# Moving twelve of sixteen gated products to GpSimd, and the value steps to the head of the stage

## The edit

The gated products of units 0 to 11 are issued on GpSimd ahead of its look-up products; units 12 to 15 stay on VectorE. The scaled values (`v_sc`) take the space of `x_in` and `y`, the turned values (`vT`) that of `hot_p`, both of which lay in the score buffer `sc` before. The value steps move: scaling from `f` 13 and 16 to `f` 0 and 3, ahead of the selection of those steps; turning from 14 and 20 to 1 and 5; raising from 16 and 22 to 3 and 8. VectorE's wait for `gates_taken` moves from `f` 0 to `f` 12 (`sums_from`), and a wait for `delta_psum` comes at `f` 19. The load of `x_in` waits for the turned values of its group. What is left out of the diff below are the declarations of semaphores and one assertion.

```diff
--- before.py
+++ after.py
@@ -50,6 +50,7 @@
 SIDE = 2
 UNIT = 2
 UNITS = LOW // UNIT
+POOL_UNITS = 12
 ROWS = GTILES * QH
 HITS = 2 * TOPK
 LOOKUPS = ROWS * TOPK // HITS
@@ -58,7 +59,7 @@
 KEYS_PER_CHUNK, SUMS_PER_CHUNK = 14, 16
 
 
-VALUES_AT, SCALE_AT, TURN_AT, RAISE_AT = 0, (13, 16), (14, 20), (16, 22)
+VALUES_AT, SCALE_AT, TURN_AT, RAISE_AT = 0, (0, 3), (1, 5), (3, 8)
 NORM_AT, EXP_AT, CODES_AT = 29, 21, 29
 
 
@@ -165,8 +166,6 @@
         silu = chunks[:, 0:GTILES, :]
         fqT = chunks[:, 0:QH // 2, :]
         sc = sb("sc", [P, GTILES, QH, 2, KEYS])
-        v_sc = sc[:, 0, :, :, :].rearrange("p h s k -> p (h s) k")
-        vT = sc[:, 1, :, :, :].rearrange("p h s k -> p h (s k)")
         best = sb("best", [P, ROWS, 2, 16])
         best_at = sb("best_at", [P, ROWS, 2, 16], U32)
         cand = sb("cand", [P, ROWS, CAND])
@@ -194,8 +193,12 @@
         at_f = hot_w[:, :, :, :, :, :].rearrange("p a b v f t -> p (a b v f t)")[:, 0:4 * ROWS * TOPK].bitcast(F32).rearrange(
             "p (r s k) -> p r s k", s=2, k=TOPK)
         xg = sb("xg", [P, NC, GT])
-        x_in = sb("x_in", [P, GTILES, E])
-        y = sb("y", [P, GTILES, E])
+        xy = sb("xy", [P, 2, GTILES, E])
+        x_in = xy[:, 0, :, :]
+        y = xy[:, 1, :, :]
+        v_sc = xy[:, :, :, :].rearrange("p a j e -> p (a j e)").rearrange("p (n d) -> p n d", d=D)
+        vT = hot_p[:, :, :, :, :].rearrange("p a v n t -> p (a v n t)").bitcast(F32).rearrange(
+            "p (j k t) -> p j k t", j=GTILES, k=PAIRS)
 
 
         x_loaded = [sem(f"x_loaded{q}") for q in range(4)]
...
@@ -299,7 +305,7 @@
             sp.wait_ge(attn_ready, 1)
             with sp.Fori(0, GROUPS) as g:
 
-                sp.wait_ge(y_ready, g * GTILES)
+                sp.wait_ge(vT_psum, g * GTILES + GTILES)
                 sp.dma_start(x_in[:, :, :], x_groups[bass.ds(g, 1), :, :, :].rearrange("g p j d -> p (g j) d")
                              ).then_inc(xin_loaded, 16)
                 sp.wait_ge(y_ready, g * GTILES + GTILES)
@@ -355,11 +361,22 @@
                         ALU.mult).then_inc(hit_coded, 1)
 
 
+            def gated_products(g):
+                pool.wait_ge(gates_taken, g * SUBS + SUBS)
+                for s in range(POOL_UNITS):
+                    pool.wait_ge(gelu_done, g * UNITS + s + 1)
+                    if s >= 2:
+                        pool.wait_ge(mixed, g * UNITS + s - 1)
+                    nc.gpsimd.tensor_tensor(gated[:, s % 2, :, :], act_h[:, s % 2, :, :], gates[:, s * UNIT:s * UNIT + UNIT, :],
+                                            ALU.mult).then_inc(gated_by_pool, 1)
+
             candidate_codes(0)
             group_input(0)
             with pool.Fori(0, GROUPS - 1) as g:
+                gated_products(g)
                 candidate_codes(g + 1)
                 group_input(g + 1)
+            gated_products(GROUPS - 1)
 
 
         @block.scalar
@@ -463,14 +480,14 @@
 
             def take_values(g, j):
                 act.wait_ge(vT_psum, g * GTILES + j + 1)
-                if j:
-                    act.wait_ge(delta_psum, g * GTILES + j)
-                nc.scalar.copy(vT[:, :, :], pair[j][:, :].rearrange("p (k t) -> p k t", k=PAIRS)).then_inc(vT_taken, 1)
+                nc.scalar.copy(vT[:, j, :, :], pair[j][:, :].rearrange("p (k t) -> p k t", k=PAIRS)).then_inc(vT_taken, 1)
 
             def gelu(g, s):
                 act.wait_ge(h_psum, g * UNITS + s + 1)
-                if s >= 2:
-                    act.wait_ge(gated_ready, g * UNITS + s - 1)
+                if s >= 2 + POOL_UNITS:
+                    act.wait_ge(gated_ready, g * (UNITS - POOL_UNITS) + s - 1 - POOL_UNITS)
+                elif s >= 2:
+                    act.wait_ge(gated_by_pool, g * POOL_UNITS + s - 1)
                 nc.scalar.activation(act_h[:, s % 2, :, :], pair[2][:, s % 2 * 512:s % 2 * 512 + UNIT * GT]
                                      .rearrange("p (k t) -> p k t", t=GT), ACT.Gelu).then_inc(gelu_done, 1)
 
...
@@ -786,6 +803,8 @@
                 dve.wait_ge(v_psum, g * GTILES + j + 1)
                 if j:
                     dve.wait_ge(vT_psum, g * GTILES + j)
+                else:
+                    dve.wait_ge(y_stored, g * 16)
                 nc.vector.tensor_tensor(v_sc[:, :, :], pair[j][:, :].rearrange("p (n d) -> p n d", d=D),
                                         attn[:, bass.ds(g * GTILES + j, 1), :].rearrange("p o (n u) -> p (o n) u", u=1)
                                         .broadcast_to([P, HEADS, D]), ALU.mult).then_inc(v_scaled, 1)
@@ -793,7 +812,6 @@
             def normalised(g):
 
                 dve.wait_ge(xin_loaded, g * 16 + 16)
-                dve.wait_ge(y_stored, g * 16)
                 for j in range(GTILES):
                     t = bass.ds(g * GTILES + j, 1)
                     nc.vector.tensor_scalar(y[:, j, :], x_in[:, j, :], moments[:, t, 0], rstd[:, t],
@@ -816,22 +834,25 @@
 
             def turn(g, follows):
                 for f in range(LOW):
+                    if f in SCALE_AT:
+                        scale_values(g, SCALE_AT.index(f))
                     if follows and f == 0:
                         select(g + 1, f)
 
-                    if f == 0:
-                        dve.wait_ge(gates_taken, g * SUBS + SUBS)
-                    if f % UNIT == 0:
+                    if f % UNIT == 0 and f >= POOL_UNITS * UNIT:
                         s = f // UNIT
                         dve.wait_ge(gelu_done, g * UNITS + s + 1)
-                        if s >= 2:
-                            dve.wait_ge(mixed, g * UNITS + s - 1)
+                        dve.wait_ge(mixed, g * UNITS + s - 1)
                         nc.vector.tensor_tensor(gated[:, s % 2, :, :], act_h[:, s % 2, :, :], gates[:, f:f + UNIT, :], ALU.mult
                                                 ).then_inc(gated_ready, 1)
-                    if f in SCALE_AT:
-                        scale_values(g, SCALE_AT.index(f))
                     if f == NORM_AT:
                         normalised(g)
+                    if f == sums_from:
+                        dve.wait_ge(gates_taken, g * SUBS + SUBS)
+                        dve.sem_inc(sums_begun, 1)
+                    if follows and f == codes_from + 1:
+                        dve.wait_ge(delta_psum, g * GTILES + GTILES)
+                        dve.sem_inc(look_begun, 1)
                     if follows and f > 0:
                         select(g + 1, f)
                 if follows:
@@ -1006,7 +1027,10 @@
                 last.then_inc(h_psum, 1)
 
             def mix(g, s, follows):
-                pe.wait_ge(gated_ready, g * UNITS + s + 1)
+                if s < POOL_UNITS:
+                    pe.wait_ge(gated_by_pool, g * POOL_UNITS + s + 1)
+                else:
+                    pe.wait_ge(gated_ready, g * (UNITS - POOL_UNITS) + s + 1 - POOL_UNITS)
                 if s == 0:
                     pe.wait_ge(y_ready, g * GTILES)
                     if follows:
@@ -1047,7 +1071,7 @@
                 if part == 0:
                     pe.wait_ge(vT_taken, g * GTILES + j + 1)
                 for k in (2 * part, 2 * part + 1):
-                    last = nc.tensor.matmul(pair[3][:, j * 512 + E:j * 512 + 2 * E], vT[:, k, :], wvu_sb[:, k, :],
+                    last = nc.tensor.matmul(pair[3][:, j * 512 + E:j * 512 + 2 * E], vT[:, j, k, :], wvu_sb[:, k, :],
                                             start=False, stop=False)
                 if part == 3:
                     last.then_inc(delta_psum, 1)
```

More of the change, by code:

```diff
@@ L232, in build @@
         pick_begun = sem("pick_begun")
+        sums_begun = sem("sums_begun")
+        look_begun = sem("look_begun")
         hit_ready = sem("hit_ready")
@@ L247, in build @@
         gated_ready = sem("gated_ready")
+        gated_by_pool = sem("gated_by_pool")
         mixed = sem("mixed")
@@ L748, in select @@
                                             ALU.mult).then_inc(sel_ready, 1)
-            assert 2 * KEYS_PER_CHUNK <= 2 * ROWS and SUMS_PER_CHUNK <= ROWS and sums_from < SCALE_AT[0]
+            assert 2 * KEYS_PER_CHUNK <= 2 * ROWS and SUMS_PER_CHUNK <= ROWS
             assert codes_from < EXP_AT <= picked_from and picked_from + 2 <= CODES_AT
```

## The program it belongs to

```python
x = inputs                                   # (4, 1024, 256)
xn = layernorm(x)
# attention: scores of K and Q, triu, softmax; only its diagonal is used
v_down = einsum('nbss,nbsd->nbsd', attn, xn @ WV_down)
s = xn + mean_over_heads(v_down @ WV_up)
# experts: product keys
q1, q2 = halves of (xn @ Wq + bq)            # 8 heads x 2 x 32
v1, i1 = top_k(q1 @ K1.T, 10); v2, i2 = top_k(q2 @ K2.T, 10)
vals, best = top_k(v1[:, None] + v2[None, :], 10); expert = i1 * 64 + i2
h = gelu(xn . W_down[expert]) * softmax(vals)
f = sum over the picked experts of h * W_up[expert]
out = x + s * silu(f)
```

## Baseline

| what | value |
|---|---|
| time, median of 3 runs | 2944.29 us (2939.49 to 2946.34) |
| profiled execution, its own time | 2945.7 us |
| profiled execution, span | 2943.9 us |
| PE (TensorE matmul) busy | 2343.7 us, 80% |
| DVE (VectorE) busy | 2450.5 us, 83% |
| ACT (ScalarE) busy | 1359.2 us, 46% |
| POOL (GpSimd) busy | 246.0 us, 8% |
| gated products on DVE (L829) | 256 of mean 776 ns, 198.5 us |
| look-up products on POOL (L351) | 128 of mean 1700 ns, 217.6 us |

### Its profile

The page is one execution under the profiler, slowest core; times in us unless marked ns, Lnnn a source line. Parts: engine busy times, 40 slices in busy tenths (PEclk is TensorE's granted clock), DMA queues, the critical chain, the costliest instruction groups (busy, mean ns, idle before and its releaser), DMA issues.

```text
span 2943.9 us, 53787 instructions
## 1 busy us (share of the span) xinstructions
PE 2343.7 (80%) x16736; PEld 1596.9 (54%) x16736; DVE 2450.5 (83%) x10804; ACT 1359.2 (46%) x2231; POOL 246.0 (8%) x254
## 2 busy tenths in 40 slices
PE   4878877878787248888878888888888988888879
PEld 2333333333332137676666776666666767667667
DVE  4777777777777789999999999998999989989982
ACT  3877778777788231332323413323234133232331
POOL 0000000000000011010010110100101101011010
PEclk9899889898999669889999998898999988989979
DMA  5000000000010000000000000000000000000000
GB/s 154 5 1 4 4 1 4 1 5 4 1 61 1 4 1 1 10 8 2 9 8 2 9 1 9 8 2 9 8 3 9 1 9 8 2 9 3 7 8 4
DMA packets 36412, 29.63 MB, mean 10 GB/s; under 512 B 22256, under 2 KB 35568, under 8 KB 35824
## 3 DMA queue, kind: packets, MB, share of 16 engines
q1 hardware_dynamic: 36080, 25.73, 2.8%
HBM read 21.53 MB, written 4.19 MB: 9 GB/s over the span
## 4 chain that ended last, share of the span: by engine, by line
DVE 41%; PE 33%; issue 12%; ACT 7%; DVEq 5%; DMA 1%; ACTq 0%; SPq 0%; POOL 0%; POOLq 0%
PE pair L1004 8%; PE pair L1016 7%; DVE hot_p L776 5%; PE pair L895 5%; DVE hot_w L780 5%; PE pair L922 3%; DVE sc L668 3%; DVE best_at L672 3%; DVEq L611 3%; DVE chunks L829 3%; PE pair L1050 3%; ACT sign L405 3%; PE pair L991 2%; DVE best L670 2%; DVE best_at L666 2%
## 5 line engine op out<-in xcount | busy, mean ns | idle before, releaser
L1016 PE MATMUL pair<-wup_sb,chunks 128*128 128x256 f32 x2048 | 511.1, 394 | 124.0 <-DVE chunks L829 91.2
L474 ACT ACTIVATE chunks<-pair 128x512 f32<-128x512 f32 x256 | 152.8, 597 | 963.0 <-PE pair L1004 962.8
L1016 PEld LDWEIGHTS pair<-wup_sb,chunks 128*128 128x128 f32 x2048 | 388.4, 194 | 234.1 <-DVE chunks L829 124.8
L922 PE MATMUL pair<-qT,gates 64*128 64x512 f32 (+3 forms) x1536 | 379.6, 604 | 152.8 <-DVE low_now L614 151.2
L1004 PE MATMUL pair<-xnT,wdT 128*128 (+1 forms) x2048 | 488.4, 381 | 0.0
L420 ACT ACTIVATE masked<-masked,low_now 128x768 f32<-128x768 f32 (+7 forms) x512 | 395.5, 772 | 128.3 <-DVE low_now L614 123.9
L614 DVE CUSTOM_DVE_ANT_0 masked<-pair,sign 128x768 f32<-128x768 f32 (+7 forms) x512 | 388.1, 758 | 67.6 <-issue 0.5
L1004 PEld LDWEIGHTS pair<-xnT,wdT 128*128 128x128 f32 x2048 | 386.7, 191 | 68.0 <-issue 19.8
L460 ACT ACTIVATE gates<-pair 128x512 f32<-128x512 f32 x256 | 270.7, 1058 | 266.2 <-PE pair L991 265.9
L991 PE MATMUL pair<-hot_w,hot_p 80*128 80x32 f16 x8192 | 253.2, 181 | 164.7 <-DVE hot_w L780 163.8
L991 PEld LDWEIGHTS pair<-hot_w,hot_p 80*128 80x128 f16 x8192 | 237.5, 100 | 247.0 <-DVE hot_w L780 213.9
(11 more groups left out here) (116 smaller groups left out, 2845.6 us busy)
## 6 DMA issues: line engine op xcount, KB each, us to landing
gates<-in_L_attn_inputs_dram SPq DMA_DIRECT2D x4, 1024.0 KB, 9.5
wup_sb<-in_L_ffn_W_down_dram SPq DMA_DIRECT2D x1, 4096.0 KB, 18.8
wup_sb<-in_L_ffn_W_up_dram SPq DMA_DIRECT2D x1, 4096.0 KB, 12.7
x_in<-in_L_attn_inputs_dram SPq DMA_DIRECT2D x16, 256.0 KB, 2.7
out_dram<-y SPq DMA_DIRECT2D x16, 256.0 KB, 2.2
wvu_sb<-in_L_attn_WV_up_dram SPq DMA_DIRECT2D x1, 1024.0 KB, 18.6
wvd_sb<-in_L_attn_WV_down_dram SPq DMA_DIRECT2D x2, 512.0 KB, 18.5
wqk<-in_L_attn_WQ_dram SPq DMA_DIRECT2D x16, 64.0 KB, 1.9
```

Of the source, the lines that this page charges most:

```text
L922: last = nc.tensor.matmul(pair[k][:, c + at:c + at + m], kT[h * D:(h + 1) * D, odd, i * P:(i + 1) * P], qT[h * D:(h + 1) * D, odd, i * P + ...
L1016: last = nc.tensor.matmul(pair[3][:, j * 512:j * 512 + E], gated[:, s % 2, f % UNIT, j * P:(j + 1) * P], wup_sb[:, f, :], start=(f == 0), ...
```

## Forecast, written ahead of the run

VectorE was taken to bound the expert stage's first half, TensorE the tail. Saving 14.1 us against 13.1 us of new waits nets 1 to 3 us per group, 15 to 45 us over 15 groups: 2922 us, range 2885 to 2965.

## Measured

Slower: a run takes 1.4% more time than it did.

The changed kernel takes 2982.88 us (median of 4 runs, 2979.14 to 2991.91); the kernel before takes 2943.61 us in the runs beside it. The ratio is 1.0139, with a 95% interval of 1.0113 to 1.0165: slower by 39 us. The profiled execution has a span of 2990.1 us and is the longest of the four.

What follows compares the result with a forecast made beforehand.

Steps and rivals of the forecast that it cites:

- Taking 12 products off VectorE gives 8.4 us a group: Expert stage: ten cheap gated products and about 0.75 us net for each of two among the look-ups make 8.4 us.
- VectorE loses 5.7 us of waits: Expert stage: VectorE no longer waits for Gelu and gates, 4.2 us per group, nor 1.45 us ahead of its first MAX8.
- The first scaling costs 4.7 us: Stage head: it needs the gate stage's last value matmul, ending at 2045.7; VectorE was free at 2041.1, losing 4.7 us.
- The second scaling costs 8.4 us: Step 3: it needs values TensorE finishes about 2062; VectorE gets there about 2053.6, losing another 8.4 us.
- The net gain is 14.1 - 13.1 us: Per group: VectorE's 14.1 us of savings less 13.1 us of new waits at the head gives 1 us.
- up to 3 us if TensorE starts on warmer clocks: Stage head: net gain per group up to 3 us if TensorE's clocks are warmer or the head is shorter.
- VectorE bounds the first half of the stage and TensorE the tail: Expert stage: VectorE bounds the first half, as mix follows gated products between selection steps; TensorE bounds the tail.
- GpSimd's product fits in TensorE's 3.5 us per unit: GpSimd's gated product, bounded by its 1.66 us row, fits in TensorE's 3.5 us per unit.
- The way to a slower kernel: GpSimd also slows VectorE's single-input selection operations: 2 to 5 us per group, ending near 2965 us; slower had chance 0.27.

## Looking back

### Why the prediction was wrong

The prediction had 2922 us (2885 to 2965) and gave faster 0.6; measured were 2982.88 us, 1.4% slower than before.

**The main cause.** The value steps were moved to the head of the stage in which all experts are evaluated (VectorE's scaling of the values at steps 0 and 3 of 32, TensorE's turning and raising of them right behind). With these moves alone the kernel took 3125.7 us against 2946.99 us before; with the products on GpSimd alone it took 2878.5 us. The change is both, and the moves take away more than the products give: between the kernel with the products alone and the changed one lie 104 us. The moves delay the look-ups at the end of the stage in two ways, and both come to the same place in the changed kernel:

1. VectorE stands still at the two scalings, 14.9 us a group, since TensorE makes the values it needs only at the end of the gate stage and in steps 0 to 3. It reaches its first look-up 54.2 us after the gates are ready; before it was 49.4 us.
2. GpSimd has its look-up products behind the gated products of all 12 units in its program, and those run at TensorE's pace. TensorE now has all turning and raising to do before the product of unit 11. That product ends 53.8 us after the gates, and in the kernel with the products alone 47.9 us.

The stalls hold the look-ups where GpSimd has no gated products (with the moves alone the first look-up came at 61.5 us). GpSimd and TensorE hold them where the stalls are gone: with the value steps moved on to steps 4 and 9 of 32, VectorE was ready at 44.5 us, and GpSimd began at 53.2 us. That kernel took 2957.4 us, only 25 us less than the changed one. The remaining 79 us to the kernel with the products alone lie ahead of unit 11: from the gates to its Gelu TensorE was busy for 48.91 of 51.26 us, and with the products alone for 43.51 of 45.90 us. It had 18 raising and 8 turning matmuls more there; a step of four raising or eight turning ones takes 0.86 us, so these are about 4.7 us of the 5.4 us, and the rest is in its other instructions. 5.3 us in 15 groups are 79 us.

Where the look-ups begin decides, because 24 us follow them in every kernel with products on GpSimd, whatever TensorE has left to do: in the changed kernel VectorE is busy for 21.7 of the last 24.7 us and TensorE for 17.1. With the value steps in their old places, part of the turning and raising stands in that room; the change took it out.

This second way is read from the traces and not from a run: the kernels also differ in where the scaled and turned values are stored, and no run moved turning and raising while leaving all else. Nor was a kernel measured with look-up products placed between the gated products; whether that would give back part of GpSimd's delay (VectorE waited 8.6 us for it with the value steps at 4 and 9) is open.

**Step by step.**

- *Taking 12 products off VectorE gives 8.4 us a group.* The terms add up to 8.3 us. VectorE's work fell by 7.0 us (72.03 to 65.06 us in the group read). Part was given back: the look-up comparisons take 814 ns in the mean and not 742, as more of them run beside a GpSimd product.
- *VectorE loses 5.7 us of waits (4.2 for Gelu and the gates, 1.45 ahead of its first instruction of the stage).* It lost about 4.4 us net: 14.9 us of new stalls came and idle time rose by 10.5 us.
- *The first scaling costs 4.7 us.* 4.89 us.
- *The second scaling costs 8.4 us.* 9.98 us. The values were ready 17.9 us after the gates (2087.96 less 2070.04), not 16.2: TensorE's first mix (eight matmuls that sum up a unit) started 0.5 us later behind the slower product, and took 3.77 us, not 2.69.
- *The net gain is 14.1 - 13.1 us.* This is the step that failed. Both sides were nearly equal, and each of the errors above went the same way: 7.0 + 4.4 - 14.9 = -3.5 us. The runs show that it was the gain that was mis-sized. The moves alone were to cost 13.1 less 1.45, that is 11.6 us a group, and they cost 11.6 us (period 129.6 against 118.0; the 14.8 us of stalls there take the place of 3.0 us of older waits). The products were to give 8.4 + 4.2 = 12.6 us; alone they gave 4.0 us (114.0 against 118.0), and in the changed kernel 8.3 us (121.3 against 129.6). About 2 us of this, the wait for the gates, could be counted on either side; the gap is larger than that. The sum took every microsecond that VectorE is freed of as a microsecond of the stage. But with the products gone TensorE bounds the first part of the stage, and VectorE then waits for GpSimd: up to 7.8 us a group with the products alone. The "up to 3 us if TensorE starts on warmer clocks" went the other way: it started colder.
- *VectorE bounds the first half of the stage and TensorE the tail.* That fits the kernel before, where TensorE was busy for 26.51 of the last 26.51 us. With the products on GpSimd it is the other way round: TensorE bounds the first part (busy for 43.5 of 45.9 us with the products alone) and has room in the tail (17.1 of 24.7 us in the changed kernel). The prediction did not say this, nor that the look-ups stand behind unit 11 in GpSimd's program. It is why undoing the stalls gave 25 us and not 90 or more.
- *GpSimd's product fits in TensorE's 3.5 us per unit.* Right: it took 1.27 us, later mixes of the changed kernel follow each other every 3.45 us, and with the products alone on GpSimd the kernel was 68 us faster.
- *The way to a slower kernel would be that GpSimd slows the single-input selection operations.* The time came out beyond that side's 2965 us, and not for that reason: their means are unchanged, FIND_INDEX8 on 64 scores 219 ns before and 217 to 218 after, MATCH_REPLACE8 208 and 208, while products of units 0 to 11 run beside them.

That last point bears on a rule. The Trainium skill, SBUF — State Buffer, under "Who interferes with whom", has VectorE and GpSimd share one pair of ports as an exclusive lock, which on VectorE an operation with two inputs in SBUF takes when the GpSimd operation reads SBUF as well. The trace agrees in which operations are hit: two-input products on VectorE take 1.22 us beside GpSimd and 0.68 us alone, and the single-input ones, at 218 and 208 ns, are left alone.

### What to carry to other kernels

A unit of work moved to an idle engine enters that engine's queue: ask what already stands there, and what then waits behind the last moved piece. Here eight look-up products came behind twelve gated products that run at TensorE's pace. Ask too which engine bounds a part of the stage once the work has been moved: TensorE's turning and raising were free in the tail and cost their full time in the first part. A step that consumes another engine's result should not stand at the head of an in-order program only because its buffer is free: find in the trace when its input is ready, and put it behind work that needs nothing. And when one stall is removed and little is gained, look in the new trace for the wait that has taken its place before thinking the stall harmless.

### What the runs showed of the hardware

TensorE's clock cost more than expected after short waits. Eight matmuls of a mix took 1.89 us in the running stage; after 6.41 us of waiting 3.78 us, after 5.02 us also 3.78 us, and even after 2.91 us at the head of the stage 3.77 us. In the kernel before the same mix at the head took 2.69 us after 2.41 us. The granted clock over these mixes says the same. The changed kernel at the head, in the running stage and at unit 12:

```profile
2072.83:2076.60 3.77, 3.77 (x9) 3.02 (x10) 3.70 (x32) 0.00 (x0) 0.00 (x0) 0.50 0.02 4
2081.62:2083.51 1.89, 1.89 (x10) 1.69 (x9) 0.00 (x0) 0.35 (x1) 0.49 (x1) 1.00 0.00 0
2135.67:2139.45 3.78, 3.78 (x9) 3.06 (x10) 3.67 (x5) 0.00 (x0) 2.85 (x2) 0.50 0.00 0
```

and the kernel before at the head:

```profile
2048.11:2050.80 2.69, 2.69 (x9) 2.26 (x10) 2.60 (x21) 0.00 (x0) 0.00 (x0) 0.71 0.03 6
```

The first figure behind the times is TensorE's busy time, the one ahead of the last two the granted clock: 0.50 of 2.4 GHz, that is 1.2 GHz, over both slow mixes, and 0.71 over the one that took 2.69 us.
